# Forward Fourier stage: a quarter of the relu on GpSimd, a quarter of the mode copies on VectorE

**Profile.** The page is one execution under the profiler, slowest core; times in us unless marked ns, Lnnn a source line. Parts: engine busy times, 40 slices in busy tenths (PEclk is TensorE's granted clock), DMA queues, the critical chain, the costliest instruction groups (busy, mean ns, idle before and its releaser), DMA issues.

```text
span 1469.0 us, 33142 instructions
## 1 busy us (share of the span) xinstructions
PE 1096.4 (75%) x13245; PEld 735.9 (50%) x13245; DVE 881.6 (60%) x1365; ACT 772.2 (53%) x1454; POOL 225.7 (15%) x170
## 2 busy tenths in 40 slices
PE   3469979579979579979679954504994613999997
PEld 2256669566669566669566611102772402233333
DVE  5148889658889658889658854495116478122221
ACT  0256768656768656768656732201222412865663
POOL 2011000011000011000011021035001650032332
PEclk9879989779989889989889987855775955999999
DMA  3210011120011130011120020050000000234322
GB/s 91 66 50 2 2 46 31 31 87 2 2 46 30 31 87 2 2 47 30 32 86 2 3 67 8 13 193 0 0 0 1 0 0 0 60 63 92 71 62 45
DMA packets 47041, 54.50 MB, mean 37 GB/s; under 512 B 20583, under 2 KB 33879, under 8 KB 46423
## 3 DMA queue, kind: packets, MB, share of 16 engines
q1 hardware_dynamic: 46914, 52.68, 14.0%
HBM read 44.02 MB, written 1.82 MB: 31 GB/s over the span
## 4 chain that ended last, share of the span: by engine, by line
PE 40%; DVE 22%; issue 18%; POOL 7%; ACT 6%; DMA 4%; SPq 2%; POOLq 0%; DVEq 0%; ACTq 0%
PE ps L699 8%; PE ps L709 6%; DVE S L1253 5%; DVE phase L1253 4%; PE ps L672 4%; DVE v L1249 4%; PE ps L684 4%; DMA W<-in_fw 3%; PE ps L652 3%; PE ps L815 2%; PE ps L818 2%; DVE v L1463 2%; PE ps L593 2%; POOL v L514 2%; ACT W L1044 2%
## 5 line engine op out<-in xcount | busy, mean ns | idle before, releaser
L1309 DVE BATCH_NORM_STATS2 st<-v 128x6 f32<-128x512 f32 x256 | 163.7, 682 | 53.8 <-ACT v L1080 53.8
L452 POOL COPY Yr<-phase 128x768 f32<-128x768 f32 x32 | 48.4, 1520 | 755.6 <-DVE phase L1285 567.8
L1080 ACT ACTIVATE v<-ps,sm 128x512 f32<-128x512 f32 x192 | 116.3, 688 | 75.8 <-PE ps L709 75.8
L1223 ACT ACTIVATE v<-ps,XB 128x512 f32<-128x512 f32 x192 | 116.2, 690 | 68.8 <-PE ps L892 68.8
L593 PE MATMUL ps<-ident,v 128*128 128x128 f32 x768 | 126.6, 292 | 21.5 <-DVE v L1249 21.5
L652 PE MATMUL ps<-W,XB 128*64 128x64 f32 x1152 | 78.2, 244 | 78.2 <-issue 42.3
L1563 DVE SCALAR_TENSOR_TENSOR v<-ps,Yr,v 128x512 f32<-128x512 f32 x48 | 36.1, 751 | 166.4 <-PE ps L923 140.9
L699 PE MATMUL ps<-v,lps 64*64 64x512 f32 x1024 | 125.5, 606 | 1.9 <-ACT v L1080 1.9
L652 PEld LDWEIGHTS ps<-W,XB 128*64 128x64 f32 x1152 | 76.1, 158 | 81.6 <-issue 45.8
L709 PEld LDWEIGHTS ps<-iy,S 64*128 64x128 f16 x3072 | 85.9, 94 | 52.0 <-DVE S L1290 48.7
L892 PE MATMUL ps<-v 128*128 (+1 forms) x432 | 104.3, 382 | 0.5 <-DVE v L1509 0.5
(11 more groups left out here) (242 smaller groups left out, 2449.6 us busy)
## 6 DMA issues: line engine op xcount, KB each, us to landing
W<-in_fw SPq DMA_DIRECT2D x48, 384.0 KB, 3.9
v<-masks SPq DMA_DIRECT2D x24, 512.0 KB, 8.3
v<-norms SPq DMA_DIRECT2D x2, 3072.0 KB, 13.4
Xr<-phase SPq DMA_DIRECT2D x144, 36.0 KB, 1.9
W<-in_w SPq DMA_DIRECT2D x2, 576.0 KB, 7.2
Xr<-in_txt SPq DMA_DIRECT2D x2, 512.0 KB, 5.5
out<-Xr SPq DMA_DIRECT2D x8, 128.0 KB, 6.5
Xr<-phase SPq DMA_DIRECT2D x48, 18.0 KB, 1.8
```

The costliest lines, as they stand in the source:

```text
L1080: act.activation(v[:, o:o + 512], ps[:, OP[c % 4], :], ACT.Identity, bias=bw if l > 0 else wb).then_inc(oe_done, 1)
L1223: act.activation(hid[:, e, 512 * fh:512 * fh + 512], ps[:, m % 4, :], ACT.Gelu, bias=B1[:, m:m + 1], scale=1.0 / WS).then_inc(gelu_done, 1)
L1309: dve.bn_stats(st[:, (g * 8 + c) * 6:(g * 8 + c) * 6 + 6], v[:, o:o + 512]).then_inc(bs_done, 1)
```

**Old kernel.**

- median of 3: 1470.07 us
- profiled execution: 1470.87 us, span 1469.0 us
- PE, PEld, DVE busy in the span: 1096.4, 735.9, 881.6 us
- ACT, POOL busy in the span: 772.2, 225.7 us
- chain that ended last: PE 40%, DVE 22%, issue 18%, POOL 7%, ACT 6%
- relu L1249, all three stages: x96, 803 to 870 ns, first at 196.3 us, last at 707.8 us

**Task.**

```python
for i in range(L):                                   # L = 4
    W1, W2 = fw1[i, ..., 0] + 1j * fw1[i, ..., 1], fw2[i, ..., 0] + 1j * fw2[i, ..., 1]
    x1 = _fourier_layer(v, W1, W2)                   # rfft2, mix 24 x 12 modes, irfft2
    x2 = jnp.einsum('bcxy,cd->bdxy', v, w_w[i]) + w_b[i][None, :, None, None]
    v = x1 + x2                                      # 32 images, 32 channels, 64 x 64
    v = (v - mean) * jax.lax.rsqrt(var + BN_EPS)     # statistics over batch and space
    v = v * bn_g[i][None, :, None, None] + bn_b[i][None, :, None, None]
    if i < L - 1:
        v = jax.nn.relu(v)
```

**Change tried.** In each forward stage the last quarter of every group's relu is done by GpSimd, all eight one after another from the end of the statistics on, with a counter `pool_relu` that the transposes of block 6 wait for. The copy of the second pair of y blocks (`y_modes` of m = 1) goes from ScalarE to VectorE, placed after the `low` of the block four later, with a counter `f1d_done`.

```diff
+            def phase_a(a):                                    # gpsimd
+                pool.wait_ge(dch, (a + 1) * STEPS)
+                for g in range(G):
+                    part = v[:, g * NPOS + 3072:g * NPOS + 4096]
+                    pool.tensor_scalar(part, part, scale, nshift, ALU.mult, ALU.max).then_inc(pool_relu, 1)
             for l in range(L):
                 phase_b(l)
+                if l < L - 1:
+                    phase_a(l)
@@ tensor
                     if kind == "y" and i % 2 == 0:
-                        pe.wait_ge(relu_done, (a * G + g) * 4 + i // 2 + 1)
+                        if i == 6:
+                            pe.wait_ge(pool_relu, a * G + g + 1)
+                        else:
+                            pe.wait_ge(relu_done, (a * G + g) * 3 + i // 2 + 1)
                     if kind == "x" and i == 0:
-                        pe.wait_ge(f1e_done, (a * G + g) * 4 + 4)
+                        pe.wait_ge(f1e_done, (a * G + g) * 3 + 3)
+                        pe.wait_ge(f1d_done, a * G + g + 1)
@@
-                    if c % 2 == 0 and pair >= 2:
-                        pe.wait_ge(f1e_done, pair - 1)
+                    if c == 6 and pair >= 2:
+                        pe.wait_ge(f1d_done, (pair - 2) // 4 + 1)
+                    elif c % 2 == 0 and pair >= 2:
+                        pe.wait_ge(f1e_done, (pair - 2) // 4 * 3 + (1, 1, 2, 3)[(pair - 2) % 4])
@@ scalar
-                    if kind == "y" and i % 2 == 1:
+                    if kind == "y" and i % 2 == 1 and i != 3:
                         y_modes(g, i // 2)
@@ vector
+                def y_modes(g):
+                    dve.wait_ge(spent, a * NB + place["y", g, 3] + 1)
+                    if g > 1:
+                        dve.wait_ge(spent, a * NB + place["x", g - 2, 2] + 1)
+                    dve.tensor_copy(F1o[:, g % 2, :, 16:32],
+                                    ps[:, FP[1], 0:384].rearrange("p (x k) -> p k x", k=KR)).then_inc(f1d_done, 1)
@@
                     low(n, kind, i)
-                    if kind == "y" and i % 2 == 1 and 4 * g + i // 2 + 2 < 4 * G:
+                    if kind == "y" and i % 2 == 1 and i != 3 and 4 * g + i // 2 + 2 < 4 * G:
                         relu((4 * g + i // 2 + 2) // 4, (i // 2 + 2) % 4)
+                    if n >= 4 and order[n - 4][0] == "y" and order[n - 4][2] == 3:
+                        y_modes(order[n - 4][1])
```

More of the change, by code:

```diff
@@ L215, in build @@
             "relu_done", "turned", "high_done", "low_done", "spent", "f1e_done", "f2e_done"))
-        bias_mm, bw_done = sem("bias_mm"), sem("bw_done")
+        bias_mm, bw_done, pool_relu, f1d_done = sem("bias_mm"), sem("bw_done"), sem("pool_relu"), sem("f1d_done")
         x_stored = [sem(f"x_stored{s}") for s in range(2)]
```

**Outcome.** Run time stayed within half a per cent, up by 0.46%.

The changed kernel took 1476.05 us (median of 8, 1475.47 to 1480.06) against 1470.21 us (median of 8) for the kernel before in the same job: ratio 1.0046, 95% interval 1.0031 to 1.006, that is 4.6 to 8.8 us slower. The profiled execution has a span of 1474.0 us.

A forecast was written before the change was run, and what follows sets the result against it. The prediction took VectorE to bound the forward stages. Waits for GpSimd of 21 to 30 us in three stages against 5 us saved gave +16 to +25 us, thus 1487 us, range 1463 to 1496.

The forecast's parts named there:

- that the time would follow VectorE's work down: Forward stage: 0.27 us less VectorE work a group, 6.5 us over 24 groups, shortens the run by perhaps 5 us.
- the price of GpSimd's company: Forward stages: VectorE's relus waiting for GpSimd's cost 7 to 10 us a stage, 21 to 30 us in three.
- VectorE sets the pace, ScalarE's relief is worth nothing: Forward stage: VectorE is busy 10.00 of 10 us; ScalarE, at 8.80, had room and gains nothing.
- The copy costs about 0.45 us: Each forward group: minus a 0.72 us relu, plus a 0.45 us copy on VectorE, 9.5 us becoming 9.2.
- GpSimd and VectorE wait for each other's whole instruction: Start of each forward stage: about eight VectorE relus, most waiting 0.4 to 2.8 us, 7 to 10 us a stage.
- One GpSimd relu takes 2.8 us: Forward stage, GpSimd: twice a 512-column instruction's 1.49 us less its start; eight fill the first 25 us.
- The sum: Whole kernel: 21 to 30 us of waits against 5 saved, +16 to +25 us; slower 0.70.
- The prediction's strongest rival: Forward stages: VectorE's relu doesn't wait for GpSimd, only the saving stays, 1465 us; faster by over 0.3% had 0.21.

**Why the prediction had the direction and missed the size.**

The main cause of the slowdown is a gap in VectorE's order of work. The change takes the fourth relu of each group out of its place between the lows of y blocks 3 and 4. The relu of the third quarter, two lows ahead of block 4, then has to be followed within 1.20 us by a block that needs 1.45 us to come through TensorE and ScalarE. VectorE, saturated before, idles 0.43 us in each group, and this eats the 0.25 us saved: 9.66 us a group against 9.46. Moving that one relu a block earlier, with no work added or removed, brought the group to 9.20 us and the time from 0.46% above the kernel before to 0.13%. The second cost is that GpSimd's relus hold up some of VectorE's: with them left out (the last quarter of each group then goes on without its relu) a forward stage took 82.6 us and not 83.7, and the kernel was still 0.61% slower than the one before, which took 80.7 us a stage.

Two steps of the prediction failed: that the time would follow VectorE's work down, and the price of GpSimd's company.

Point by point:

- **VectorE sets the pace, ScalarE's relief is worth nothing.** Right. With the copy alone on VectorE a group grew by 0.46 us to 9.93 and the kernel by 0.82%.
- **The copy costs about 0.45 us, so VectorE's work falls from 9.5 to 9.2 us a group and some 5 us are saved.** The work was sized rightly (0.46 us; 9.21 us a group when nothing else intervened). That the time would follow the work was the step that failed. It would need VectorE's queue to stay filled, and the prediction doesn't ask what the removed relu covered: without it VectorE, busy 10.00 of 10 us before, was busy 9.73. The best case, with that relu moved a block earlier and no relu on GpSimd, saved 3.1 us in three stages, not 5: the first two groups of a stage took some 0.75 us more than before, 2.3 us in three stages, most of it VectorE idle again where the fourth relu had stood.
- **GpSimd and VectorE wait for each other's whole instruction, 7 to 10 us a stage.** This term was mis-sized by a factor of four to nine. It was read from two-input products and a scan of 6144 elements, and carried over to a one-input relu of 1024. Measured by leaving GpSimd's relus out, the term is 1.15 us a stage with the gap present and 1.8 us with the third quarter's relu moved earlier (81.45 against 79.66 us). Of the eleven VectorE relus a stage beside GpSimd three or four were long, by 0.1 to 0.8 us, and the first of these was hidden, since the first low comes 2.65 us after the start in either kernel. The Trainium skill (SBUF — State Buffer, section "SBUF: two separate sides") has the shared port pair locked for the whole instruction, between a GpSimd instruction and a VectorE one in a two-port mode or with two SBUF inputs. No view shows the mode of VectorE's relu; if it uses the pair, as those that were held up suggest, by the page every one begun beside GpSimd would have waited until its end, and these traces don't agree: four a stage took 0.80 us wholly inside a GpSimd relu.
- **One GpSimd relu takes 2.8 us.** It took 3.77 us where nothing held it up, 4.2 in the median. The estimate came from an instruction with one arithmetic step, and the relu has two and a pair of scalars for each partition; which of these costs the time no run shows. Eight of 2.8 us are 22 us, which the prediction put at 25; eight took 33. The length itself cost nothing here, as GpSimd keeps ahead of block 6 of every group and TensorE is never seen waiting for it.
- **The sum.** +17 us was forecast, +6.8 us (4.6 to 8.8) was measured. The forecast found the right side because a term that was far too large stood in for one that wasn't seen: of the 3.05 us that a stage grew, 1.15 were GpSimd's and 1.9 VectorE's idle time, net of the saving (0.7 in the first group, 0.2 in each of the next six). That the side came out right was luck as far as the cause goes. The prediction's strongest rival was that VectorE's relu doesn't wait at all, with 1465 us; without any GpSimd relu it was 1477.5 us, 0.61% above the kernel before.

Left open: no run closed the idle time of a stage's first two groups, so its cause is read from the trace and not tested; and the kernel without GpSimd's relus was 6.2 to 11.9 us slower than the one before, of which its stages explain 5.7.

**What to carry to other kernels.**

In a software pipeline that an in-order engine keeps full, an instruction that is taken away may have been covering somebody's round trip. Before moving one, read in the timeline how long the next block takes from its release on this engine back to it (here 1.45 us through two other engines) and how much work the engine has left to put in between (1.92 us before, 1.20 us after), and move the releasing instruction earlier along with it. A wait read between one pair of operations is a price for that pair alone: look for a row with the operands and sizes of the new pair, or give the term a wide range.

**What the runs showed of the hardware.**

GpSimd's and VectorE's one-input fp32 relus, both 128x1024 in place in SBUF, ran side by side for part of their time. From the changed kernel's timelines, first GpSimd's, then VectorE's, and after these a pair from the kernel with only the relu quarter moved:

```profile
209.24 8.51 POOL L460 TENSOR_SCALAR v<-v,sm 128x1024 f32<-128x1024 f32 x2
...
221.92 3.77 POOL L460 TENSOR_SCALAR v<-v,sm 128x1024 f32<-128x1024 f32 x1
...
212.75 1.34 DVE L1263 TENSOR_SCALAR v<-v,sm 128x1024 f32<-128x1024 f32 x1
...
223.56 0.80 DVE L1263 TENSOR_SCALAR v<-v,sm 128x1024 f32<-128x1024 f32 x1
...
217.97 11.29 POOL L460 TENSOR_SCALAR v<-v,sm 128x1024 f32<-128x1024 f32 x3
...
225.78 1.45 DVE L1260 TENSOR_SCALAR v<-v,sm 128x1024 f32<-128x1024 f32 x1
```

The first row is two GpSimd relus merged, the second of which begins at 213.54. The VectorE relu at 223.56 begins 1.64 us into a GpSimd relu and costs neither engine anything (0.80 and 3.77 us, the shortest of each). The one at 212.75, 0.8 us before the end of a GpSimd relu, takes 0.54 us longer. The first stage shows the same at 197.14 (0.65 us after a start, 1.61 us) and 216.87 (0.87 us before an end, 1.42 us). So the two get in each other's way near the beginning and the end of the GpSimd instruction and not in its middle; what happens there, these traces don't say. All three traces with GpSimd relus are regular in this. VectorE relus begun 1.0 to 2.9 us into a GpSimd relu, and over before its last 0.8 us, took 0.80 us. Those held up near its end all ended 0.55 us after it; those held up near its beginning ended at one time too, 2.04 us before its end, as the one at 225.78 (0.28 us after the third GpSimd relu of its row began at 225.49) that ended at 227.23. GpSimd's relu took 4.2 to 4.6 us and not 3.77 where a VectorE relu still ran over its beginning, so it was held up as well. In the kernel before, a two-input VectorE product of 6144 elements (L1465, at 992.88 us) was held up for 12.9 us by a GpSimd product, so the kind of operation matters or its length does; the runs don't tell which.
